# A window-attention and graph-expert kernel: the first layer norm's statistics move from VectorE to GpSimd

## The chip, the cores and the metric

The kernel runs on one core of a Trainium2 chip. The metric is the device time of one execution in microseconds (us). The reader meets five engines: TensorE (PE in the profile, its weight loads PEld), VectorE (DVE), ScalarE (ACT), GpSimd (POOL) and SyncE (SP), which here only issues DMAs.

## What is computed

`x` holds 32 images of 32 x 32 tokens with 128 channels. The reference is, cut down:

```python
def reference(x, ...):
    x = x + conv(ln_c(x))          # two rounds of 8x8-window attention, the second shifted by 4; ln_c: eps 1e-6, over channels
    t = x.reshape(B, H * W, C)
    return t + ffn(ln_t(t))        # ln_t: eps 1e-5; ffn: graph attention over 524288 edges gives router scores,
                                   # top 2 of 4 experts, each a 128 -> 256 -> 128 gelu network
def ln_c(v, eps=1e-06):
    m = mean(v, axis=-1); s = var(v, axis=-1)
    return (v - m) / sqrt(s + eps)
```

The change concerns the mean and variance in `ln_c` alone. Beside the attention, the kernel sorts the 524288 edges (and the 32768 self loops) by destination node, since the graph part walks them in that order.

## The kernel before

Three parts run one after another: `attention` (the window attention, both layer norms, and the sort of the edges in between), `edges` (the graph part and the experts) and `combine`. The change lies in `attention`.

`attention` goes through steps `n` from -2 to 36, each of eight slots `j` (`PAIRS` is 8). In step `n` the first attention round works on image `n` (stream A) and the second on image `n - 2` (stream B). Every engine runs its own list, written out by these loops; semaphores tie the lists together, and each engine takes its instructions strictly in the order written.

In each slot VectorE first takes the row maxima of the scores out of the PSUM banks and subtracts them (`less_maximum`, L1096 and L1098). Every second slot it scales attention outputs (`normalised_output`, L1082 and L1085). In slot 4 it runs `bn_stats` over the eight 128 x 128 tiles of the input image `n + 2` (`statistics(0, ...)`, L980), after a wait for that image's DMA. In slots 6 and 7 it adds the residual (L1065) and runs `bn_stats` over the sum (`statistics(1, ...)`), for the second layer norm. What is left of each slot is filled with min and max operations of the sort (L991 and L996, L992 and L997), which read two operands from SBUF and write one. How many of them stand in each slot is decided ahead of time by `place_sort`, from the spare time that `spare(slot)` gives: `SLOT_US`, less what the other work of the slot is taken to cost.

GpSimd has two tasks per step. `deviation(0, n + 2)` turns the six numbers that `bn_stats` left for each row of the input image into a mean and a factor (fifteen instructions on 128 x 8 elements, L557 to L571), then `deviation(1, n - 3)` does the same for the sum. `link` makes GpSimd wait for its own last instruction. ScalarE normalises the input image in slots 1 and 2 of the next step (`head_normalised`, L688), which needs `deviation(0)`'s result; PE turns it in slot 3. SyncE loads the next input image (`load_x`, L435) once ScalarE has read the one before, since there is one buffer `xin`.

The names in rows: `attn_xin` is the input image, `attn_st` what `bn_stats` writes, `attn_nw` the 128 x 8 numbers of `deviation`, `attn_keys` the keys that are sorted, `attn_score` the PSUM banks with scores, `attn_S` and `attn_mx` the scores less their maximum and the maxima.

Of the kernel before, what the change touches and what calls it, by code (L numbers as in the profile page):

```python
# [21 lines left out]
ALU = mybir.AluOpType  # L22
# [3 lines left out]
P = 128  # L26
# [201 lines left out]
IMAGES = 32  # L228
SIDE = 32
TOKENS = SIDE * SIDE  # L230
TILES = TOKENS // P
# [24 lines left out]
def attention(nc, x, w_qkv, b_qkv, w_o, b_o, w_gat, att_src, att_dst, edge_index, x2_out, tnT_out, node_rows, sorted_keys):  # L256
# [8 lines left out]
    with ExitStack() as ctx:  # L265
        def sb(name, shape, dt=F32):
            return ctx.enter_context(nc.sbuf_tensor("attn_" + name, shape, dt))
# [4 lines left out]
        def sem(name):  # L272
            return ctx.enter_context(nc.semaphore("attn_" + name))
# [35 lines left out]
        att = [sb(f"att{h}", [P, PAIRS // 2, 2, P]) for h in range(2)]  # L309
        rsum = [sb(f"rsum{i}", [P, OUT_SLOTS, 2 * HEADS]) for i in range(2)]  # L310
        attT = [sb(f"attT{s}", [P, BANK]) for s in range(2)]
        st6 = [sb(f"st6{i}", [P, TILES, 6]) for i in range(2)]
        nw = [sb(f"nw{i}", [P, 8, TILES]) for i in range(2)]

        score_bank = ps("score", [P, 2, BANK])
# [9 lines left out]
        s_xin = sem("s_xin")  # L325
# [16 lines left out]
        s_x2st = sem("s_x2st")  # L342
        s_tst = sem("s_tst")
        s_hst = sem("s_hst")
        s_moment = [sem("s_momentf"), sem("s_momentc")]
        s_dev = sem("s_dev")
        s_dst = sem("s_dst")
        s_src = sem("s_src")
# [16 lines left out]
               "FT0": -1, "FT1": -1, "Ao1": 1, "Bo1": 3, "Ap1": 1, "Bp1": 3, "Ak0": -1, "Aq0": -1, "CH0": 5,  # L365
               "Bk0": 1, "Bq0": 1, "CZ0": 3, "CZ1": 3, "Ao0": 0, "Bo0": 2, "CT0": 4, "CT1": 4, "A": 0, "B": 2}
        FIRST_STEP, LAST_STEP = -2, IMAGES + 5
        SLOT_US = 8.05

        def spare(slot):  # L370
            k, j = divmod(slot, PAIRS)
            n = k + FIRST_STEP
            if n < 0:
                return 3.0 if n == -1 and j > 0 else 0.0
            two = LAG["B"] <= n < IMAGES
            busy = (2.5 if two else 1.5) + 0.8
            busy += {4: 3.6, 6: 3.2, 7: 1.8}.get(j, 0.0)
            return SLOT_US - (0.0 if two else 1.5) - busy

        def mask_of(j, e):  # L380
# [136 lines left out]
        def _(pool):  # L517
# [27 lines left out]
            def link(ins):  # L545
                ins.then_inc(s_dev, 1)
                deviations[0] += 1
                pool.wait_ge(s_dev, deviations[0])

            def deviation(k, m):  # L550

                v, half, y, h, shift, gap, square, total = (nw[k][:, i, :] for i in range(8))
                eps = (EPS_LN, EPS_TOKEN)[k]
                (mean0, sum0), (mean1, sum1) = ((st6[k][:, :, 3 * i + 1], st6[k][:, :, 3 * i + 2]) for i in range(2))

                pool.wait_ge(s_moment[k], (1, 2)[k] * (m + 1))
                pool.tensor_tensor(shift, mean0, mean1, ALU.add)  # L557
                pool.tensor_tensor(total, sum0, sum1, ALU.add)
                link(pool.tensor_tensor(gap, mean0, mean1, ALU.subtract))
                pool.tensor_scalar(total, total, 1.0 / P, eps, ALU.mult, ALU.add)  # L560
                link(pool.tensor_tensor(square, gap, gap, ALU.mult))
                link(pool.tensor_scalar(square, square, 0.25, None, ALU.mult))
                link(pool.tensor_tensor(v, total, square, ALU.add))
                pool.tensor_scalar(half, v, -0.5, None, ALU.mult)
                link(pool.tensor_scalar(shift, shift, -0.5, None, ALU.mult))
# [355 lines left out]
        def _(dve):  # L921
# [53 lines left out]
            def statistics(k, src, tiles, m):  # L975
                if m > 0:

                    dve.wait_ge(s_stat[k], m)
                for j in tiles:
                    last = dve.bn_stats(st6[k][:, j, :], src[:, j, :])  # L980
                last.then_inc(s_moment[k], 1)

            def sorting():

# [116 lines left out]
            for n in steps:  # L1101
                for j in range(PAIRS):
                    if streams(n):
                        less_maximum(n, j)
                    sorts = sort_operations.get((n - FIRST_STEP) * PAIRS + j, 0)
                    k, i = later(n, j, 3)
                    if streams(k) and i % OUT_SLOTS == OUT_SLOTS - 1:

                        for _ in range(sorts // 2):
                            next(sort)  # L1110
                        sorts -= sorts // 2
                        normalised_output(k, i + 1 - OUT_SLOTS)
                    if j == 4 and 0 <= n + 2 < IMAGES:
                        dve.wait_ge(s_xin, 16 * (n + 2) + 16)
                        statistics(0, xin, range(TILES), n + 2)
                    if j == 6 and active("CZ0", n):
                        residual(n)
                        statistics(1, x2, range(0, TILES // 2), n - LAG["CZ0"])
                    if j == 7 and active("CZ0", n):
                        statistics(1, x2, range(TILES // 2, TILES), n - LAG["CZ0"])  # L1120
# [783 lines left out]
```

## Time and profile before

| what | us |
|---|---|
| median of 3 runs | 7942.87 (7937.85 to 7949.43) |
| the profiled execution | 7936.93 |
| its span in the trace | 7935.2 |
| start of `attention` to the first score read by VectorE | 0 to 58 |
| rest of `attention` with the sort | 58 to 1988 |
| `edges` | 1988 to about 7500 |
| `combine` | about 7500 to 7935 |

The median is 5.9 us above the profiled execution. An instruction's time in a row is from its start to its end; consecutive instructions of VectorE overlap by some 0.08 us, so the distance between starts is a little less than the time in the row. A row of GpSimd also includes time in which the instruction stood waiting for its operands.

### The profile page before, as it was taken

What the parts mean: (1) busy time and instruction counts of PE and PEld (TensorE: products, weight loads), DVE (VectorE), ACT (ScalarE), POOL (GpSimd) and SP (SyncE); (2) the same over time, 40 slices, a digit from 0 to 9 for tenths busy, and PEclk for the clock granted to TensorE, in tenths of its full rate; (3) what the DMA queues carried; (4) which work ended last, traced back from release to release, by engine and by line L of the source; (5) the groups of instructions that cost most, each with busy time, mean ns of one, the idle gap of its engine ahead of it and who ended that gap; (6) DMA issues with size and microseconds to landing.
All of it is one profiled execution on the core that took longest, in us unless ns stands there. A gap on an engine that the chain in (4) does not pass through costs nothing. (4 is left out here: it accounts for less than half of the span.)

```text
span 7935.2 us, 104157 instructions
## 1 busy us (share of the span) xinstructions
PE 4179.4 (53%) x31501; PEld 2289.3 (29%) x31501; DVE 4967.3 (63%) x14677; ACT 2166.5 (27%) x3953; POOL 4989.8 (63%) x5600
## 2 busy tenths in 40 slices
PE   5889999997454354344344345445345435434200
PEld 3566666665122122122122112112112212212100
DVE  9999999998454554554454455455455455455368
ACT  4777777775001011001001001001001100100045
POOL 3232222222777777777777777777777777777674
PEclk9999999998556556556556556656555655655555
DMA  1122222212111111111121111121111111111268
GB/s 50 55 59 59 57 58 58 61 54 67 42 33 33 38 38 33 34 43 33 33 44 33 33 44 33 33 44 33 33 44 33 33 41 36 33 33 44 80 201 269
DMA packets 503707, 419.05 MB, mean 53 GB/s; under 512 B 160530, under 2 KB 400194, under 8 KB 502722
## 3 DMA queue, kind: packets, MB, share of 16 engines
q1 hardware_dynamic: 355698, 356.82, 14.2%
q0 software_dynamic: 147552, 56.96, 7.3%
q8 instruction: 187, 3.06, 0.2%
q14 instruction: 270, 2.21, 0.1%
HBM read 203.37 MB, written 176.45 MB: 48 GB/s over the span
## 5 line engine op out<-in xcount | busy, mean ns | idle before, releaser
L1574 POOL DMA_INDIRECT edge_G<-node_rows,edge_src x4352 | 4154.3, 955 | 1326.5 <-issue 1326.5
L1623 PE MATMUL edge_cbank<-edge_ohh,edge_ohl 128*128 128x256 bf16 x4096 | 1415.1, 394 | 2946.9 <-DVE edge_ohh L1391 2874.5
L1623 PEld LDWEIGHTS edge_cbank<-edge_ohh,edge_ohl 128*128 128x128 bf16 x4096 | 425.9, 104 | 3929.4 <-DVE edge_ohh L1391 3756.9
L1391 DVE TENSOR_SCALAR edge_ohh<-edge_iob,edge_dlf 128x256 bf16<-128x256 bf16 x4096 | 1194.0, 298 | 0.1
L1390 DVE TENSOR_SCALAR edge_ohl<-edge_iob,edge_dlf 128x128 bf16<-128x128 bf16 x4096 | 1085.9, 266 | 14.8 <-DVE edge_dlf L1384 14.3
L1599 ACT ACTIVATE edge_hid<-edge_hbank,edge_b1c 128x512 f32<-128x512 f32 x512 | 351.8, 687 | 2489.9 <-PE edge_hbank L1630 2489.9
L1349 DVE COPY edge_O<-edge_O 128x24 f32<-128x24 f32 x64 | 12.4, 193 | 1531.4 <-DMA edge_G<-node_rows,edge_src 1531.4
L557 POOL TENSOR_TENSOR attn_nw<-attn_st 128x8 f32<-128x8 f32 x64 | 81.1, 1267 | 1343.2 <-DVE attn_st L980 1343.2
L1403 DVE TENSOR_TENSOR edge_yo<-edge_ybank,edge_b2r 128x512 f32<-128x512 f32 x256 | 177.1, 692 | 942.4 <-PE edge_ybank L1639 942.4
L1602 ACT ACTIVATE edge_w<-edge_w 128x272 f32<-128x272 f32 x64 | 27.5, 429 | 2408.5 <-DVE edge_w L1363 2408.5
L1630 PE MATMUL edge_hbank<-edge_xt,edge_w 128*128 128x512 f32 x1024 | 585.8, 720 | 1.2 <-ACT edge_hid L1599 1.2
L1639 PE MATMUL edge_ybank<-edge_w,edge_hid 128*128 128x128 f32 x4096 | 474.0, 277 | 54.4 <-ACT edge_hid L1599 54.4
L1639 PEld LDWEIGHTS edge_ybank<-edge_w,edge_hid 128*128 128x128 f32 x4096 | 462.2, 192 | 107.0 <-issue 100.6
L991 DVE TENSOR_TENSOR attn_keys<-attn_keys 128x1024 f32<-128x1024 f32 (+1 forms) x340 | 476.8, 1402 | 6.5 <-DVE attn_keys L996 0.5
L996 DVE TENSOR_TENSOR attn_keys<-attn_keys 128x1024 f32<-128x1024 f32 (+1 forms) x340 | 476.4, 1401 | 0.0
L860 PE MATMUL attn_score<-attn_km,attn_qT 64*64 64x256 f32 x4096 | 291.7, 397 | 100.5 <-DVE attn_S L1098 92.3
L1096 DVE TENSOR_REDUCE attn_mx<-attn_score 128x16 f32<-128x1024 f32 (+1 forms) x272 | 314.1, 1155 | 43.8 <-PE attn_score L865 24.2
L1098 DVE TENSOR_TENSOR attn_S<-attn_score,attn_mx 128x1024 f32<-128x1024 f32 (+1 forms) x272 | 316.0, 1162 | 9.3
L1765 POOL DMA_INDIRECT comb_srow<-state_rows,end_index x256 | 263.4, 1029 | 87.2 <-issue 77.7
L731 ACT ACTIVATE attn_pT<-attn_turn 128x1024 f32<-128x1024 f32 (+1 forms) x272 | 264.9, 974 | 164.0 <-PE attn_turn L879 162.6
L894 PE MATMUL attn_out<-attn_vx,attn_pT 128*64 128x34 f32 x8192 | 296.2, 227 | 14.1 <-DVE attn_att L1085 14.1
L1630 PEld LDWEIGHTS edge_hbank<-edge_xt,edge_w 128*128 128x128 f32 x1024 | 200.4, 228 | 340.2 <-ACT edge_hid L1599 254.4
(244 smaller groups left out, 6448.5 us busy)
## 6 DMA issues: line engine op xcount, KB each, us to landing
edge_G<-node_rows,edge_src POOLq DMA_INDIRECT x4352, 2.4
expert_out<-edge_yo SPq DMA_DIRECT2D x64, 1024.0 KB
comb_ye<-expert_out SPq DMA_DIRECT2D x32, 2048.0 KB, 13.6
state_rows<-edge_O SPq DMA_DIRECT2D x64, 816.0 KB, 3.5
attn_km<-attn_kT SPq DMA_DIRECT2D x1024, 32.0 KB, 2.0
attn_xin<-in_x SPq DMA_DIRECT2D x32, 512.0 KB, 4.2
attn_xres<-in_x SPq DMA_DIRECT2D x32, 512.0 KB, 5.0
x_rows<-attn_x SPq DMA_DIRECT2D x32, 512.0 KB, 3.1
```

Of the source, the lines that this page charges most:

```text
L894: last = pe.matmul(out_bank[e * WTOK:(e + 1) * WTOK, j % OUT_SLOTS, c:c + VW], pT[j % 2][:, st, g, e * WTOK:(e + 1) * WTOK], vx[st][:, 2 * ...
L991: return dve.tensor_tensor(out, a, b, ALU.min)
L996: return dve.tensor_tensor(out, a, b, ALU.max)
L1096: dve.tensor_reduce(top, scores, AX_X, ALU.max).then_inc(s_mx, 1)
L1098: dve.tensor_tensor(S[j % RING_S][:, :, lo:hi, :, :].rearrange("p a s h k -> p a (s h) k"), scores, top.unsqueeze(3).to_broadcast([P, 2, ( ...
L1390: dve.tensor_scalar(ohl[:, t % RING, :], iob[:, 0:P], dlf[:, 0, t:t + 1], None, ALU.is_equal)
L1391: dve.tensor_scalar(ohh[:, t % RING, :], iob[:, :], dlf[:, 1, t:t + 1], None, ALU.is_equal).then_inc(s_oh, 1)
L1574: pool.indirect_dma_start(G[b][:, t, :], None, node_rows, bass.IndirectOffsetOnAxis(ap=src[b][:, t:t + 1], axis=0)).then_inc(s_g[b][2 * t ...
L1599: act.activation(hid[:, k, :], hbank[k % 2][:, :], ACT.Gelu, bias=b1c[:, k:k + 1]).then_inc(s_ge, 1)
L1623: pe.matmul(cbank[b][:, 0:HI], ohl[:, t % RING, :], ohh[:, t % RING, :], start=(t == 0), stop=(t == HC - 1)).then_inc(s_ohp, 1)
L1630: pe.matmul(hbank[k % 2][:, :], w1[:, k // HB, (k % HB) * P:(k % HB + 1) * P], xt[b][:, :], start=True, stop=True).then_inc(s_l1, 1)
L1639: last = pe.matmul(ybank[t % 2][:, x * P:(x + 1) * P], hid[:, x * HB + h, t * P:(t + 1) * P], w2[:, x, h, :], start=(h == 0), stop=(h == H ...
```

## The change

For the input image, the statistics no longer come from VectorE. `deviation(0, m)` on GpSimd waits for the image's DMA itself, adds the 128 channels by halves (512 sums per partition, then 256, and so on down to 8), subtracts the mean from the image, squares the result, and adds by halves again: 25 instructions in place of 15. VectorE keeps `bn_stats` for the sums (`statistics(tiles, m)`), and loses the eight of slot 4. `SLOT_US` goes from 8.05 to 7.6 and slot 4 is no longer charged 3.6 in `spare`.

```diff
-        SLOT_US = 8.05
+        SLOT_US = 7.6
@@ spare
-            busy += {4: 3.6, 6: 3.2, 7: 1.8}.get(j, 0.0)
+            busy += {6: 3.2, 7: 1.8}.get(j, 0.0)
@@ gpsimd
+            def summed(out, src):
+
+                size = P // 2
+                while size:
+                    dst = folded[:, :, 0:size] if size > 1 else out.unsqueeze(2)
+                    link(pool.tensor_tensor(dst, src[:, :, 0:size], src[:, :, size:2 * size], ALU.add))
+                    src, size = folded, size // 2
+
@@ deviation
+                if k == 0:
+                    pool.wait_ge(s_xin, 16 * m + 16)
+                    summed(total, xin)
+                    link(pool.tensor_scalar(shift, total, -1.0 / P, None, ALU.mult))
+                    link(pool.tensor_tensor(apart[:, :, :], xin[:, :, :], shift.unsqueeze(2).to_broadcast([P, TILES, P]), ALU.add))
+                    link(pool.tensor_tensor(apart[:, :, :], apart[:, :, :], apart[:, :, :], ALU.mult))
+                    summed(total, apart)
+                    link(pool.tensor_scalar(v, total, 1.0 / P, eps, ALU.mult, ALU.add))
+                    link(pool.tensor_scalar(half, v, -0.5, None, ALU.mult))
@@ vector
-                    if j == 4 and 0 <= n + 2 < IMAGES:
-                        dve.wait_ge(s_xin, 16 * (n + 2) + 16)
-                        statistics(0, xin, range(TILES), n + 2)
```

VectorE's list in slot 4 of step 17, from one reading of scores to the next, before (the keys' operations are the sort):

```order
L1096 TENSOR_REDUCE attn_mx<-attn_score 128x16 [waits attn_s_pt,attn_s_sc]
L1098 TENSOR_TENSOR attn_S<-attn_score,attn_mx 128x1024 [waits attn_s_mx]
L1082 RECIPROCAL attn_rsum<-attn_out 128x32 [waits attn_s_full1,attn_s_full0,attn_s_pv]
L1085 TENSOR_TENSOR attn_att<-attn_out,attn_rsum 128x512 [waits attn_s_recip]
L980 BN_STATS attn_st<-attn_xin 128x6 [waits attn_s_statf,attn_s_xin]
L980 BN_STATS attn_st<-attn_xin 128x6 x7
L991 TENSOR_TENSOR attn_keys<-attn_keys 128x2x512 [waits attn_s_sort]
```

And the same slot now:

```order
L1116 TENSOR_REDUCE attn_mx<-attn_score 128x16 [waits attn_s_pt,attn_s_sc]
L1118 TENSOR_TENSOR attn_S<-attn_score,attn_mx 128x1024 [waits attn_s_mx]
L1011 TENSOR_TENSOR attn_keys<-attn_keys 128x4x256 [waits attn_s_sort]
L1102 RECIPROCAL attn_rsum<-attn_out 128x32 [waits attn_s_full1,attn_s_full0,attn_s_pv]
L1105 TENSOR_TENSOR attn_att<-attn_out,attn_rsum 128x512 [waits attn_s_recip]
L1016 TENSOR_TENSOR attn_keys<-attn_keys 128x4x256
L1011 TENSOR_TENSOR attn_keys<-attn_keys 128x8x128 [waits attn_s_sort]
```

The eight `bn_stats` are gone from the slot, and it holds three operations of the sort instead of one; slots 0 and 2 hold three instead of four. A step holds 24 of them before and now.

GpSimd's list at its first image, before (`attn_nw<-attn_st` reads what VectorE left):

```order
L557 TENSOR_TENSOR attn_nw<-attn_st 128x8 [waits attn_s_momentf,attn_s_c]
L558 TENSOR_TENSOR attn_nw<-attn_st 128x8
L559 TENSOR_TENSOR attn_nw<-attn_st 128x8
L560 TENSOR_SCALAR attn_nw<-attn_nw 128x8 [waits attn_s_dev]
L561 TENSOR_TENSOR attn_nw<-attn_nw 128x8
```

And now, from the same place in its list:

```order
L557 TENSOR_TENSOR attn_folded<-attn_xin 128x512 [waits attn_s_xin,attn_s_c]
L557 TENSOR_TENSOR attn_folded<-attn_folded 128x8x32 [waits attn_s_dev]
L557 TENSOR_TENSOR attn_folded<-attn_folded 128x8x16 [waits attn_s_dev]
L557 TENSOR_TENSOR attn_folded<-attn_folded 128x8x8 [waits attn_s_dev]
L557 TENSOR_TENSOR attn_folded<-attn_folded 128x8x4 [waits attn_s_dev]
L557 TENSOR_TENSOR attn_folded<-attn_folded 128x8x2 [waits attn_s_dev]
L557 TENSOR_TENSOR attn_nw<-attn_folded 128x8 [waits attn_s_dev]
L567 TENSOR_SCALAR attn_nw<-attn_nw 128x8 [waits attn_s_dev]
L568 TENSOR_TENSOR attn_apart<-attn_xin,attn_nw 128x1024 [waits attn_s_dev]
L569 TENSOR_TENSOR attn_apart<-attn_apart 128x1024 [waits attn_s_dev]
L557 TENSOR_TENSOR attn_folded<-attn_apart 128x512 [waits attn_s_dev]
```

The wait for VectorE's moments became a wait for the image's DMA, and instructions on 512 and 1024 elements per partition stand where all had eight. The lists of PE and ScalarE differ only in the slots of the sort's own transposes, and SyncE's is the same.

## Rows read from the trace of the kernel before

**Rows 1.** Stretches: us, busy of each engine (instructions), PE clock, DMA share, GB/s

```profile
58.00:1988.00 1930.00, 1706.31 (x22224) 1195.77 (x22224) 1831.82 (x2151) 1406.57 (x2522) 536.64 (x951) 0.97 0.21 57
1026.55:1084.64 58.09, 54.36 (x716) 38.24 (x715) 55.09 (x68) 46.29 (x85) 16.34 (x30) 1.00 0.21 58
```

**Rows 2.** Groups of VectorE in one step, 1026.55 to 1084.64: busy, mean ns, idle

```profile
L996 DVE TENSOR_TENSOR attn_keys<-attn_keys 128x1024 f32<-128x1024 f32 x12 | 14.6, 1220 | 0.0
L991 DVE TENSOR_TENSOR attn_keys<-attn_keys 128x1024 f32<-128x1024 f32 x12 | 14.6, 1218 | 0.1
...
L980 DVE BATCH_NORM_STATS2 attn_st<-attn_xin 128x6 f32<-128x128 f32 x9 | 1.9, 277 | 0.0
```

**Rows 3.** Groups of VectorE over ten steps, 900 to 1480: reading the scores

```profile
L1096 DVE TENSOR_REDUCE attn_mx<-attn_score 128x16 f32<-128x1024 f32 x81 | 98.6, 1218 | 11.8 <-PE attn_score L860 8.2 <-PE attn_score L865 3.5
```

**Rows 4.** Timeline of VectorE around the statistics: start us, us, line, operation

```profile
1026.55 1.64 DVE L980 BATCH_NORM_STATS2 attn_st<-attn_xin 128x6 f32<-128x128 f32 x8
1028.10 1.21 DVE L991 TENSOR_TENSOR attn_keys<-attn_keys 128x1024 f32<-128x1024 f32 x1
...
1031.62 1.22 DVE L996 TENSOR_TENSOR attn_keys<-attn_keys 128x1024 f32<-128x1024 f32 x1
1032.87 1.23 DVE L991 TENSOR_TENSOR attn_keys<-attn_keys 128x1024 f32<-128x1024 f32 x1
1034.01 1.22 DVE L996 TENSOR_TENSOR attn_keys<-attn_keys 128x1024 f32<-128x1024 f32 x1
```

**Rows 5.** Timeline of GpSimd at the same time

```profile
1028.27 1.11 POOL L557 TENSOR_TENSOR attn_nw<-attn_st 128x8 f32<-128x8 f32 x1 [28.23 <-DVE attn_st L980]
1029.34 0.20 POOL L558 TENSOR_TENSOR attn_nw<-attn_st 128x8 f32<-128x8 f32 x1
...
1031.46 1.67 POOL L566 TENSOR_TENSOR attn_nw<-attn_nw,attn_minus_half 128x8 f32<-128x8 f32 x1
1033.21 0.95 POOL L567 TENSOR_TENSOR attn_nw<-attn_nw 128x8 f32<-128x8 f32 x1
```

**Rows 6.** Timeline of VectorE, first 8 us

```profile
3.94 1.73 DVE L932 TENSOR_SCALAR attn_mi<-attn_mi 128x64 int32<-128x64 int32 x1
...
6.00 1.63 DVE L936 CAST attn_ones<-attn_ident 128x128 bf16<-128x128 f32 x1
...
7.59 0.29 DVE L938 TENSOR_SCALAR attn_masks<-attn_mi 128x64 bf16<-128x64 int32 x1
```

**Rows 7.** Timeline of GpSimd, the same 8 us

```profile
3.71 3.84 POOL L531 MEMSET attn_vx<- 128x2176 f32 x2
```

**Rows 8.** Groups of GpSimd before 15 us: its larger instructions

```profile
L540 POOL MEMSET attn_km<- 128x4096 f32 x2 | 7.0, 3512 | 0.0
L531 POOL MEMSET attn_vx<- 128x2176 f32 x2 | 3.8, 1954 | 0.1
...
L521 POOL TENSOR_SCALAR_AFFINE_SELECT attn_ident<-attn_ident 128x128 f32<-128x128 f32 x1 | 0.3, 292 | 0.0
```

**Rows 9.** Timeline of the start, four engines

```profile
24.90 0.58 POOL L571 TENSOR_TENSOR attn_nw<-attn_nw 128x8 f32<-128x8 f32 x1
...
41.40 1.13 PE L860 MATMUL attn_score<-attn_km,attn_qT 64*64 64x256 f32 x8 [5.57 <-DMA attn_km<-attn_kT]
...
46.57 4.38 POOL L557 TENSOR_TENSOR attn_nw<-attn_st 128x8 f32<-128x8 f32 x1 [21.09 <-DVE attn_st L980]
...
57.87 0.68 DVE L1096 TENSOR_REDUCE attn_mx<-attn_score 128x8 f32<-128x512 f32 x1
...
64.80 1.65 ACT L688 ACTIVATE attn_normed<-attn_xin,attn_nw 128x128 f32<-128x128 f32 x4 [4.86 <-POOL attn_nw L571]
```

**Rows 10.** Timeline of SyncE's queue and ScalarE: one image is loaded, and normalised

```profile
1014.91 0.58 SPq L435 DMA_DIRECT2D attn_xin<-in_x  x1
...
1060.89 1.64 ACT L688 ACTIVATE attn_normed<-attn_xin,attn_nw 128x128 f32<-128x128 f32 x4
```

**Rows 11.** The page's section on DMA issues: KB each, us to landing

```profile
attn_xin<-in_x SPq DMA_DIRECT2D x32, 512.0 KB, 4.2
```

More of the change, by code:

```diff
@@ L311, in attention @@
         attT = [sb(f"attT{s}", [P, BANK]) for s in range(2)]
-        st6 = [sb(f"st6{i}", [P, TILES, 6]) for i in range(2)]
+        st6 = sb("st6", [P, TILES, 6])
+        apart = sb("apart", [P, TILES, P])
+        folded = sb("folded", [P, TILES, P // 2])
         nw = [sb(f"nw{i}", [P, 8, TILES]) for i in range(2)]
@@ L344, in attention @@
         s_hst = sem("s_hst")
-        s_moment = [sem("s_momentf"), sem("s_momentc")]
+        s_moment = sem("s_moment")
         s_dev = sem("s_dev")
@@ L553, in deviation @@
                 eps = (EPS_LN, EPS_TOKEN)[k]
[L554 to L565, printed above, removed]
+                if k == 0:
[7 more added lines that the diff above has]
+                    link(pool.tensor_scalar(half, v, -0.5, None, ALU.mult))
+                else:
+                    (mean0, sum0), (mean1, sum1) = ((st6[:, :, 3 * i + 1], st6[:, :, 3 * i + 2]) for i in range(2))
+                    pool.wait_ge(s_moment, 2 * (m + 1))
+                    pool.tensor_tensor(shift, mean0, mean1, ALU.add)
+                    pool.tensor_tensor(total, sum0, sum1, ALU.add)
+                    link(pool.tensor_tensor(gap, mean0, mean1, ALU.subtract))
+                    pool.tensor_scalar(total, total, 1.0 / P, eps, ALU.mult, ALU.add)
+                    link(pool.tensor_tensor(square, gap, gap, ALU.mult))
+                    link(pool.tensor_scalar(square, square, 0.25, None, ALU.mult))
+                    link(pool.tensor_tensor(v, total, square, ALU.add))
+                    pool.tensor_scalar(half, v, -0.5, None, ALU.mult)
+                    link(pool.tensor_scalar(shift, shift, -0.5, None, ALU.mult))
@@ L973, in make_keys, with statistics @@
                 dve.tensor_scalar(rows, rows, NODE_BITS, None, ALU.logical_shift_left).then_inc(s_loops, 1)
-            def statistics(k, src, tiles, m):
+            def statistics(tiles, m):
                 if m > 0:
-                    dve.wait_ge(s_stat[k], m)
+                    dve.wait_ge(s_stat[1], m)
                 for j in tiles:
-                    last = dve.bn_stats(st6[k][:, j, :], src[:, j, :])
-                last.then_inc(s_moment[k], 1)
+                    last = dve.bn_stats(st6[:, j, :], x2[:, j, :])
+                last.then_inc(s_moment, 1)
             def sorting():
@@ L1112, in _ @@
                         normalised_output(k, i + 1 - OUT_SLOTS)
-                    if j == 4 and 0 <= n + 2 < IMAGES:
-                        dve.wait_ge(s_xin, 16 * (n + 2) + 16)
-                        statistics(0, xin, range(TILES), n + 2)
                     if j == 6 and active("CZ0", n):
                         residual(n)
-                        statistics(1, x2, range(0, TILES // 2), n - LAG["CZ0"])
+                        statistics(range(0, TILES // 2), n - LAG["CZ0"])
                     if j == 7 and active("CZ0", n):
-                        statistics(1, x2, range(TILES // 2, TILES), n - LAG["CZ0"])
+                        statistics(range(TILES // 2, TILES), n - LAG["CZ0"])
                     if n == -1 and j == 0:
```

## The prediction

> **What bounds the kernel now.** I read the stretches first, then the stretch that the change touches. `attention` with the sort runs from 58 to 1988 us, and VectorE is busy 1831.82 of those 1930.00 us, more than any other engine [rows 1]. One step of the steady part, from one `bn_stats` of an input image to the next, takes 58.09 us, and VectorE is busy for 55.09 of them, PE for 54.36, GpSimd for 16.34 [rows 1]. VectorE's idle time is small and has one name: over ten steps its readings of the scores stood 11.8 us in wait of PE, 1.2 us a step [rows 3]. So VectorE sets the pace, PE is close behind it, and the rest of the kernel (`edges`, `combine`) does not see the change. What is taken off VectorE in a step is worth its full time up to a few us; what is put onto it costs the same.
>
> **What VectorE loses.** The eight `bn_stats` of an input image run from 1026.55 to the next instruction's start at 1028.10 [rows 4], which is 1.55 us in a step. There are 32 images, so the most that this can give is 32 x 1.55 = 50 us, 0.6% of the kernel. Nothing else leaves VectorE: the step still holds 24 sort operations, twelve of each line [rows 2]. The new `SLOT_US` with the charge of slot 4 gone only deals them out anew: before, five slots with 4.75 us of spare time and three with 1.15, 1.55 and 2.95 make 29.4 us; now six with 4.3 and two with 1.1 and 2.5 make 29.4 too. Slots come out more even, which could save at most the 1.2 us a step that VectorE waits for PE [rows 3]; PE, at 54.36 of 58.09 us [rows 1], leaves it little more. I take this as nothing, and keep plus or minus 1 us a step for the range.
>
> **What GpSimd gets.** Per image, two sums by halves of 512 + 256 + 128 + 64 + 32 + 16 + 8 = 1016 elements per partition each, and two instructions on 1024: 4080 elements with two operands. The trace has no GpSimd instruction of that kind above eight elements, so the price per element is bounded by the nearest rows [rows 8]. From below: the two MEMSETs give (3512 - 1954) / (4096 - 2176) = 0.81 ns per element for a write that reads nothing. From above: AFFINE_SELECT reads one operand, 292 ns for 128 elements, 2.28 ns each with its start in it, and two operands could cost it twice, 4.6 ns. I take AFFINE_SELECT, the only one that reads more than eight elements, less about 0.1 us of start: 1.5 ns; and for the second operand one more pass at MEMSET's rate: 1.5 + 0.8 = 2.3, rounded to 2.2 ns. 4080 x 2.2 = 9.0 us per image in which GpSimd reads SBUF.
>
> **What that does to VectorE.** Sort operations are VectorE instructions with both operands in SBUF, and the rows show that they and GpSimd's reads do not go on together. GpSimd's L557 starts at 1028.27, when a sort operation has just begun at 1028.10 (it ends at 1029.31), and lasts 1.11 us where its neighbour L558 takes 0.20; L567, 0.95 us from 1033.21, ends at 1034.16, just after the sort operation from 1032.87 ends at 1034.10 [rows 4, 5]. So far it is GpSimd that waits. Its instructions on eight elements are too short to show the other direction: the sort operation behind L567 takes its usual 1.22 us. But the start of the kernel shows VectorE in the waiting place: L932 takes 1.73 us on 64 elements and L936 1.63 us on 128, where L938 takes 0.29 on 64 [rows 6]. All that time GpSimd is in two MEMSETs, 3.71 to 7.55 [rows 7], of 1.95 us each [rows 8]; L932 ends at 5.67 and L936 at 7.63, as they end. These are other kinds of instruction, but it is VectorE that stands until GpSimd is through.
>
> The Trainium skill, SBUF — State Buffer, "SBUF: two separate sides", says that VectorE and GpSimd share one pair of ports, that an instruction of VectorE with two SBUF inputs and one of GpSimd that reads SBUF cannot hold it together, and that whoever starts first keeps it for the whole instruction. The rows above agree in one direction for this pair of kinds, and in the other only for MEMSET. GPSIMD Engine Reference, "Performance versus the Vector engine", gives 4497 ns for a float32 add of 2048 elements on GpSimd; by that, an estimate of 2.2 ns per element, the sum below would be the same. No row here has such an add.
>
> I take it that the lock works both ways. Sort operations are 24 x 1.14 us (the distance of starts, 1032.87 to 1034.01) plus about 0.1 us before every second one, 28.7 of 58.09 us, a share of 0.49 [rows 1, 2, 4]. So of GpSimd's 9.0 us about 0.49 x 9.0 = 4.4 us meet a sort operation that is ready and must wait. Of these I let 0.5 us vanish in the wait for PE. Net per step: 4.4 - 0.5 - 1.55 = +2.35 us. Steps 2 to 29 have a `deviation(0)` beside both streams: 28 x 2.35 = +66 us.
>
> **The start.** GpSimd's first `deviation` ends at 25.5 us, the first scores start on PE at 41.40 and last 1.13 us, and VectorE, which has been sorting, reads them only at 57.87: 15.3 us of cover [rows 9]. The second `deviation` shows what a busy VectorE does to a GpSimd chain: one instruction alone stands 4.38 us, and fifteen small ones take from 46.57 to 64.80, 1.2 us each, with ScalarE idle 4.86 us at the end [rows 9]. The first chain now has 25 instructions. Three are through by about 18; the other 22 at 1.2 us are 27 us, the large ones among them add about 6, and VectorE's longest operations at that time another 6: the end is near 57, 32 later than before. The scores come at 42.5 + 32 = 75, and VectorE, which gains 1.55 and loses some 6 to the lock, is ready at 62. It reads them at 75 in place of 57.87: +17 us. The second and third images, whose steps are short (one stream), pay again, some 5 us each, as ScalarE waits longer than its 4.86. Together +27 us, with 0 to 45 as ends (0 if GpSimd is let in at once).
>
> **What stays covered.** In the steady part the image is asked for at 1014.91 [rows 10] and lands 4.2 us later [rows 11], at about 1019; ScalarE needs the numbers at 1060.89 [rows 10]. That is 41 us for a chain of 9.0 us of reading and 25 instructions. At worst each waits for a whole sort operation, 25 x 1.2 = 30 us, and the power function adds 1.67 [rows 5]: 41 us. At half of that it takes 26. So ScalarE should not wait, and `deviation(1)`, queued behind on GpSimd, starts about when it does now.
>
> **Sum.** +66 + 27 = +93 us on the profiled execution of 7936.9 us, 8029.9. That execution stands 5.9 us under the median of the runs, so the forecast for the median is 8029.9 + 5.9, about 8036 us. Its own range: at 1.6 ns (two passes at MEMSET's rate) the net is 0.49 x 6.5 - 2.05 = +1.2 a step, 33 us, and with 15 for the start 7991; at 3.0 ns (two of 1.5) 0.49 x 12.2 - 2.05 = +3.9, 110 us, and with 45 for the start 8098.
>
> **Rivals.**
> - Only GpSimd gives way. For it: each sort operation in the rows takes 1.22 us, whether GpSimd waits or not [rows 4, 5]. Against: VectorE stood behind MEMSET [rows 6, 7]. VectorE then keeps its 1.55 us, 28 x 1.55 = 43, and the start costs 27, since GpSimd's long chain there is shown: 7943 - 16 = 7927.
> - The same, and the start is hidden, if GpSimd's larger instructions slip in as fast as its small ones do with VectorE elsewhere: the full 50 us, 7893. Decided by whether the first scores still come before VectorE's list reaches them, 15 us of cover. Against it: the 18 us of the second chain [rows 9]. This and the one before are the outcomes on the other side.
> - The lock is real but the elements are cheap, at MEMSET's 0.81 ns: 4080 x 0.81 = 3.3 us, 1.6 us of delay against 1.55 saved; only a start of 15 to 20 us is left, about 7960. Against: no row has an instruction that reads two operands at that price.
>
> **How the numbers follow.** The forecast has 0.70, only GpSimd giving way 0.14, cheap elements 0.09, everything hidden 0.07. A measurement tells 0.2%, 16 us, from no change. Faster: all of the last and half of the second, 0.14. Same: the other half of the second and a part of the third (a start near 15), 0.11. Slower: the forecast and the rest of the third, 0.75. The range leaves out the fastest rival, the low half of the second and what lies above the forecast's upper end: 7925 to 8098.
>
> **What would show it.** In the new profile the L557 group on 512 elements and L568 and L569 on 1024 should take at least 1.1 and 2.2 us, more where they wait. Sort operations should show times well above 1.22 us, or gaps before them that end with GpSimd: 100 to 130 us in all over the stretch. The step should be about 60.4 us instead of 58.1, and VectorE's first reading of scores should come near 75 us. If sort operations keep 1.22 us throughout, the lock has only one direction and the first rival holds; if the 1024-element instructions take under 1 us, the third. A step above 62 us with ScalarE idle ahead of L688 would mean that GpSimd's chain has outgrown its 41 us, which I have not priced beyond the upper end.

## The result and the profile after

| | us |
|---|---|
| before, median of 6 runs | 7943.19 (7937.85 to 7949.43) |
| after, median of 6 runs | 8039.53 (8029.43 to 8042.28) |
| ratio, 95% interval | 1.0120 [1.0107, 1.0133] |
| after, the profiled execution | 8053.14 (span 8051.4) |

The change costs 96 us. The profiled execution of after lies 13.6 us above the median of its runs, so times per step read from its rows are somewhat too long.

The groups of the sort on VectorE over the whole of `attention`, first before, then after (busy us, mean ns, idle; the two lines have moved from L991 and L996 to L1011 and L1016):

```profile
L991 DVE TENSOR_TENSOR attn_keys<-attn_keys 128x1024 f32<-128x1024 f32 x282 | 344.1, 1220 | 5.6 <-DVE attn_keys L996 0.5
L996 DVE TENSOR_TENSOR attn_keys<-attn_keys 128x1024 f32<-128x1024 f32 x282 | 344.0, 1220 | 0.0
L991 DVE TENSOR_TENSOR attn_keys<-attn_keys 128x2048 f32<-128x2048 f32 x56 | 128.1, 2287 | 0.8
L996 DVE TENSOR_TENSOR attn_keys<-attn_keys 128x2048 f32<-128x2048 f32 x56 | 127.8, 2283 | 0.0
```

```profile
L1011 DVE TENSOR_TENSOR attn_keys<-attn_keys 128x1024 f32<-128x1024 f32 x282 | 383.7, 1361 | 7.6
L1016 DVE TENSOR_TENSOR attn_keys<-attn_keys 128x1024 f32<-128x1024 f32 x282 | 377.1, 1337 | 0.0
L1011 DVE TENSOR_TENSOR attn_keys<-attn_keys 128x2048 f32<-128x2048 f32 x56 | 141.5, 2527 | 0.6
L1016 DVE TENSOR_TENSOR attn_keys<-attn_keys 128x2048 f32<-128x2048 f32 x56 | 138.0, 2464 | 0.0
```

The same operations take 72.7 us more on 1024 elements and 23.6 more on 2048. How that comes about is seen where VectorE's slot 5 meets GpSimd's sums. The timeline of after, VectorE and then GpSimd (start us, us, line, operation); before, each such operation took 1.22 us [rows 4]:

```profile
1048.35 2.50 DVE L1016 TENSOR_TENSOR attn_keys<-attn_keys 128x1024 f32<-128x1024 f32 x1
1050.88 2.19 DVE L1011 TENSOR_TENSOR attn_keys<-attn_keys 128x1024 f32<-128x1024 f32 x1
1052.99 1.75 DVE L1016 TENSOR_TENSOR attn_keys<-attn_keys 128x1024 f32<-128x1024 f32 x1
1054.78 1.36 DVE L1011 TENSOR_TENSOR attn_keys<-attn_keys 128x1024 f32<-128x1024 f32 x1
```

```profile
1047.87 1.89 POOL L569 TENSOR_TENSOR attn_apart<-attn_apart 128x1024 f32<-128x1024 f32 x1
1049.84 2.14 POOL L557 TENSOR_TENSOR attn_folded<-attn_apart 128x512 f32<-128x512 f32 x1
1052.06 4.88 POOL L557 TENSOR_TENSOR attn_folded<-attn_folded 128x256 f32<-128x256 f32 x5
```

They take turns. L569 ends at 1049.76, and the sort operation issued at 1048.35 ends 1.09 us later, at 1050.85. L557, issued at 1049.84, ends 1.13 us after that, at 1051.98; the next sort operation ends 1.09 us after L557, at 1053.07. Four sort operations lose 2.92 us in this one slot. GpSimd's own prices, from the tile's instructions (min, median and max ns):

```profile
L557 POOL TENSOR_TENSOR attn_folded<-attn_xin x32: 1261/1987/3399, 15.7 to 1813.2; 128x512 f32<-128x512 f32 x32
L568 POOL TENSOR_TENSOR attn_apart<-attn_xin,attn_nw x32: 1893/1895/3897, 25.5 to 1820.2; 128x1024 f32<-128x1024 f32 x32
```

The start, against [rows 9]: the end of GpSimd's first chain, VectorE's first reading of scores, and ScalarE's second and third image:

```profile
56.76 1.06 POOL L591 TENSOR_TENSOR attn_nw<-attn_nw 128x8 f32<-128x8 f32 x1
```

```profile
74.92 0.69 DVE L1116 TENSOR_REDUCE attn_mx<-attn_score 128x8 f32<-128x512 f32 x1 [13.70 <-PE attn_score L880]
```

```profile
91.57 1.65 ACT L708 ACTIVATE attn_normed<-attn_xin,attn_nw 128x128 f32<-128x128 f32 x4 [12.86 <-POOL attn_nw L591]
...
132.42 1.65 ACT L708 ACTIVATE attn_normed<-attn_xin,attn_nw 128x128 f32<-128x128 f32 x4 [5.75 <-POOL attn_nw L591]
```

The steady part, as sixteen steps of before and of after, each from VectorE's first score reading of one step to that of the step sixteen later (the columns of [rows 1]):

```profile
647.30:1561.44 914.14, 850.99 (x11262) 599.81 (x11262) 878.57 (x1056) 717.24 (x1300) 258.40 (x479) 1.00 0.21 59
```

```profile
699.18:1670.45 971.27, 874.24 (x11262) 614.82 (x11261) 920.27 (x929) 720.25 (x1298) 470.00 (x633) 0.97 0.20 55
```

That is 57.13 us a step before and 60.70 after. VectorE's busy time rose, though eight instructions a step left it. PE does the same work in 23 us more, at a clock of 0.97 in place of 1.00, which nothing in the prediction accounts for. PE's waits for VectorE grew from 6.9 us to 42.6 over the sixteen steps, 36 us; these two, less 1.4 us of waits for ScalarE that fell away, make up the 57 us by which the stretch is longer. The longest of these waits, before and after (us in total, times, longest us):

```profile
PE attn_score L860 <- DVE attn_S L1098: 3.5, 8, 0.6
```

```profile
PE attn_score L880 <- DVE attn_S L1118: 31.3, 26, 2.4
```

### The profile page after: what moved, and what is told of

Same layout as the page of the kernel before. It is cut to its first block and busy times, and to the rows that moved or that the text cites. A ratio compares the mean times of both kernels' runs of the same rounds, so it can differ in the third digit from the quotient of the medians.

```text
span 8051.4 us, 104189 instructions
## 1 busy us (share of the span) xinstructions
PE 4219.4 (52%) x31501; PEld 2315.8 (29%) x31501; DVE 5031.8 (62%) x14421; ACT 2170.8 (27%) x3953; POOL 5432.8 (67%) x5920
## 5 line engine op out<-in xcount | busy, mean ns | idle before, releaser
L1011 DVE TENSOR_TENSOR attn_keys<-attn_keys 128x1024 f32<-128x1024 f32 (+1 forms) x340 | 529.7, 1558 | 8.2
L1016 DVE TENSOR_TENSOR attn_keys<-attn_keys 128x1024 f32<-128x1024 f32 (+1 forms) x340 | 519.6, 1528 | 0.0
L557 POOL TENSOR_TENSOR attn_folded<-attn_xin 128x512 f32<-128x512 f32 x32 | 63.1, 1972 | 630.5 <-DMA attn_xin<-in_x 630.5
L899 PE MATMUL attn_turn<-attn_ident,attn_S 128*128 128x128 f32 x2048 | 303.3, 293 | 0.0
```

Source lines behind the costliest of these rows:

```text
L1011: return dve.tensor_tensor(out, a, b, ALU.min)
L1016: return dve.tensor_tensor(out, a, b, ALU.max)
```

## The experiments

The table gives for each kernel the ratio to before, the difference of medians (each against executions of before from the same round), and three numbers a step, worked out from the trace over the same sixteen steps: the distance between VectorE's first score readings; what the sort operations on 1024 elements took beyond 1.22 us each; and VectorE's waits.

| kernel | ratio, 95% interval | us over before | us a step | sort beyond 1.22 | waits |
|---|---|---|---|---|---|
| before | | | 57.13 | 0 | 1.42 |
| after | 1.0120 [1.0107, 1.0133] | +96 | 60.70 | 3.91 | 2.43 |
| e1_reads | 1.0023 [1.0014, 1.0032] | +19 | 57.28 | 0.92 | 0.69 |
| e2_writes | 1.0005 [0.9996, 1.0015] | +5 | 57.07 | 0 | 1.37 |
| e5_reads_early | 1.0096 [1.0081, 1.0112] | +80 | 59.65 | 3.17 | 0.92 |
| e3_old_deal | 1.0085 [1.0071, 1.0098] | +67 | 58.50 | 3.23 | 1.15 |
| e10_deal_only | 1.0031 [1.0019, 1.0043] | +25.5 | 58.01 | 0 | 2.07 |
| e6_start | 1.0095 [1.0080, 1.0111] | +75 | 60.38 | 3.89 | 2.11 |
| e4_pieces | 1.0072 [1.0059, 1.0086] | +59 | 57.24 | 0.88 | 1.96 |
| e8_no_reads | 0.9977 [0.9968, 0.9987] | -17 | 56.90 | 0 | 2.35 |
| e9_no_reads_old_deal | 0.9984 [0.9974, 0.9993] | -13 | 56.88 | 0 | 2.49 |
| e7_all | 0.9998 [0.9989, 1.0007] | -3 | 57.09 | 0.86 | 1.91 |
| e11_timed | 0.9998 [0.9989, 1.0007] | -3 | 56.91 | 0.13 | 2.40 |

### Reads or writes: e1_reads and e2_writes

The kernel before, with GpSimd's added work on scratch data behind its own `deviation(0)`, from step 2 on; e2 writes as many elements twice and reads none.

```diff
+            def more():
+                for _ in range(2):
+                    src, size = apart, P // 2
+                    while size:
+                        link(pool.tensor_tensor(folded[:, :, 0:size], src[:, :, 0:size], src[:, :, size:2 * size], ALU.add))
+                        src, size = folded, size // 2
+                    link(pool.tensor_tensor(apart[:, :, :], apart[:, :, :], apart[:, :, :], ALU.mult))
...
                     deviation(0, n + 2)
+                    if n >= 2:
+                        more()
```

> The kernel before, with VectorE's statistics, deal of the sort and GpSimd's chains as they were; only, in steps 2 to 29 GpSimd afterwards also adds and squares a scratch tile (two sums by halves and two squares of 1024, 4080 elements of two operands, the amount that the change adds), whose result nobody reads or waits for. Theory A, a reading GpSimd instruction holds up VectorE's two-operand sort operations: the changed kernel's sort operations are some 96 us longer in all, 3 us an image, so 28 x 3 = +84 us, about 8027 (8005 to 8060). Theory B, the change costs because ScalarE or PE gets GpSimd's longer chain late: nothing waits for this work, so 7943 within 16 us.

> As the one with reads, but the extra work of steps 2 to 29 is MEMSETs of the same scratch tiles: 8160 elements that are written and none read, at 0.81 ns 6.6 us an image. Theory A, it is the reading that excludes VectorE's two-operand operations: 7943 within 16 us, and sort operations of 1.22 us. Theory A2, any GpSimd instruction that touches SBUF holds them up: 0.49 x 6.6 = 3.2 us a step, 28 x 3.2 = +90 us, about 8033.

The sort's groups over `attention`, e1 and then e2:

```profile
L1009 DVE TENSOR_TENSOR attn_keys<-attn_keys 128x1024 f32<-128x1024 f32 x282 | 357.5, 1268 | 0.0
L1004 DVE TENSOR_TENSOR attn_keys<-attn_keys 128x1024 f32<-128x1024 f32 x282 | 348.7, 1236 | 5.6 <-DVE attn_keys L1009 0.5
```

```profile
L1006 DVE TENSOR_TENSOR attn_keys<-attn_keys 128x1024 f32<-128x1024 f32 x282 | 343.9, 1220 | 5.6 <-DVE attn_keys L1011 0.5
L1011 DVE TENSOR_TENSOR attn_keys<-attn_keys 128x1024 f32<-128x1024 f32 x282 | 343.5, 1218 | 0.0
```

GpSimd's reads lengthen sort operations, its writes don't, though e2's MEMSETs stand beside sort operations for 3.0 us a step: the lock has both directions, and for these operations it is the reading that takes it. The Trainium skill, SBUF — State Buffer, "Who interferes with whom", says just this: a VectorE instruction with two SBUF inputs contends with a GpSimd instruction that reads SBUF, and not with one that only writes it; the trace agrees (1268 against 1218 ns). But neither theory's number came out: 19 us, where the lock was to cost 84 and its absence nothing. The slots tell why. e1's reads ran behind `deviation(0)`, in slots 6 and 7 (0.73 and 0.15 us of the 0.92), and the changed kernel's in slots 3 to 5.

### The same reads at another place: e5_reads_early

e1, with the scratch reads ahead of `deviation(0)`, as soon as the image has landed.

```diff
-                    deviation(0, n + 2)
                     if n >= 2:
+                        pool.wait_ge(s_xin, 16 * (n + 2) + 16)
                         more()
+                    deviation(0, n + 2)
```

> As the run with extra reads (the kernel before, whose results stay as they were, plus 4080 two-operand elements that nobody waits for, in steps 2 to 29), but GpSimd does them before its own chain, as soon as the input image has landed, which is where the changed kernel has its chain: slots 3 to 5, with up to four sort operations in a row, in place of slots 6 and 7, where VectorE mostly does other things. Theory A1, a collision needs a sort operation that is ready while GpSimd reads, so the place decides: about 3.2 us a step as in the changed kernel with the old deal, 28 x 3.2 = +90 us over the kernel before (60 to 110). Theory A2, the price hangs on the amount of reading alone: the same +20 us as with the reads in slots 6 and 7.

It cost 80 us, four times e1's price for the same instructions. The place decides: of the 3.17 us a step, slots 3 and 5, with 4.75 us of spare time each for the sort, have 1.54 and 1.43, and slot 4, in which `bn_stats` stands in place of sort operations, 0.20.

### The deal of the sort: e3_old_deal and e10_deal_only

e3 is the changed kernel with the old numbers for `spare`; e10 is the kernel before with the new ones, and nothing else.

```diff
e3_old_deal, against after
-        SLOT_US = 7.6
+        SLOT_US = 8.05
...
-            busy += {6: 3.2, 7: 1.8}.get(j, 0.0)
+            busy += {4: 3.6, 6: 3.2, 7: 1.8}.get(j, 0.0)
```

> The changed kernel with the old table of spare time (SLOT_US 8.05, slot 4 charged 3.6), so that the sort's operations stand in the slots as they did before. My prediction took the new deal as nothing, within 1 us a step: 8040 within 16 us. The rival: VectorE's waits for PE's scores grew from 11.8 to 20.4 us over ten steps, and if the new deal is what did it, the old one gives back 0.9 us a step, 28 x 0.9 = 25 us, about 8014.

> The kernel before with only the new table of spare time (SLOT_US 7.6, slot 4 not charged), VectorE keeping bn_stats in slot 4. If the new deal by itself costs waits for PE in slots 0 and 1, as in the run without reading (where slot 1 took 7.78 us in place of 7.55 and slot 0 gave back only 0.47 for the sort operation that left it), about 1 us a step: +28 us over the kernel before (12 to 40). If it does so only beside GpSimd's reading, no change, within 12 us.

The two totals are alike (25.5 us by e10; after less e3 is 1.0120 - 1.0085, 0.35% or 28 us), but they are not made of the same. No sort operation takes longer in e10, so there it is not the lock. Between e3 and after the lock grows too, from 3.23 to 3.91 us a step, 19 us in 28 steps: the new deal puts two more sort operations into slot 4, where GpSimd reads, and there they lose 2.10 us a step in place of 0.41. With the new numbers slot 4 of e10 lasts 8.52 us on average in place of 6.06, as more sort operations stand beside the `bn_stats` that this kernel still has; in after it lasts 9.03, with the lock's delays in the place of `bn_stats`. What a step then does is in e10's stretches, four steps in a row:

```profile
892.48:954.29 61.81, 55.76 (x711) 39.19 (x711) 55.53 (x66) 45.94 (x85) 19.05 (x37) 0.97 0.21 60
954.29:1011.28 56.99, 53.49 (x732) 38.11 (x732) 55.20 (x66) 45.03 (x82) 13.24 (x23) 1.00 0.22 62
1011.28:1072.06 60.78, 53.64 (x681) 37.60 (x678) 55.36 (x67) 44.41 (x80) 19.05 (x38) 0.97 0.19 53
1072.06:1129.05 56.99, 53.76 (x710) 38.08 (x710) 55.21 (x67) 45.54 (x85) 14.96 (x23) 1.00 0.22 61
```

Of e10's sixteen steps four have a clock of 0.97 (61.81, 60.78, 59.84 and 59.96 us). The other twelve take (928.22 - 242.39) / 12 = 57.15 us each, as before's 57.13. So the loss of these sixteen steps, 14 us, stands in the four in which PE was granted its lower clock for a while. The lower clock is the smaller part of it: PE's busy time is 3.4 us above before's (854.43 against 850.99), its waits for VectorE 11.4 (18.3 against 6.9). The section on the hardware comes back to it.

### The start: e6_start

The changed kernel, with VectorE's `bn_stats` for the first four images.

```diff
-                if k == 0:
+                if k == 0 and m >= 4:
                     pool.wait_ge(s_xin, 16 * m + 16)
                     summed(total, xin)
...
+                    if j == 4 and 0 <= n + 2 < 4:
+                        dve.wait_ge(s_xin, 16 * (n + 2) + 16)
...
+                            last = dve.bn_stats(st6f[:, t, :], xin[:, t, :])
```

> The changed kernel, but VectorE's bn_stats serve the first four images as before; GpSimd's long chain begins with the fifth. If the start costs what the trace shows, VectorE reads the first scores near 57 us in place of 75 and the next images no longer pay either: 25 us less than the changed kernel, +73 us over the kernel before (60 to 85). If the delay of the start is hidden later, no change: +97.

VectorE reads the first scores at 58.02 us again:

```profile
58.02 0.68 DVE L1118 TENSOR_REDUCE attn_mx<-attn_score 128x8 f32<-128x512 f32 x1
```

The kernel is 75 us over before in place of 96, so the start is worth about 20. Two intervals of 0.0013 to 0.0016 to either side lie in that difference, some 16 us.

### Smaller pieces: e4_pieces

The changed kernel, with GpSimd's instructions on 1024, 512 and 256 elements cut into pieces of 128.

```diff
-                    link(pool.tensor_tensor(dst, src[:, :, 0:size], src[:, :, size:2 * size], ALU.add))
+                    some = min(TILES, P // size)
+                    for t in range(0, TILES, some):
+                        c = slice(t, t + some)
+                        link(pool.tensor_tensor(dst[:, c], src[:, c, 0:size], src[:, c, size:2 * size], ALU.add))
...
```

> The changed kernel with GpSimd's instructions on 1024, 512 and 256 elements cut into pieces of 128, each with its own wait for the piece before; the same elements are read. If a sort operation waits for the GpSimd instruction that is under way and no longer, a piece holds it for at most 0.3 us and GpSimd then waits a whole sort operation, so most of the reading moves to times at which VectorE reads scores: of 3 us an image some 1.2 are left, 28 x 1.8 = 50 us less, about 7990 (7965 to 8015). If only the sum of the reading counts, it stays at 8040 or gets longer with the added instructions, up to 8060.

In the steady part the lock nearly goes: 0.88 us a step in place of 3.91, and 57.24 us. The start pays for it: there VectorE runs one long sort operation after another, and a piece waits behind each. Eight pieces of L576 take 12.76 us, 1.6 each, where after's one L569 took 3.82 at this place. The first scores are read ten us later still. GpSimd's row of the pieces, and VectorE's first reading:

```profile
44.20 12.76 POOL L576 TENSOR_TENSOR attn_apart<-attn_apart 128x128 f32<-128x128 f32 x8
```

```profile
84.83 0.69 DVE L1123 TENSOR_REDUCE attn_mx<-attn_score 128x8 f32<-128x512 f32 x1 [25.72 <-PE attn_score L887]
```

By step 3 this kernel is 63 us behind before, and at the end of the sort 64 (2029.98 against 1966.22): all of its loss lies in the start. Against after 50 us less was expected and 37 came (96 less 59), near it by luck: the steps gained more than was expected, and the loss at the start was not expected at all.

### What taking VectorE's work away is worth: e8 and e9

The changed kernel without the statistics of the input on either engine; e9 has the old deal too.

```diff
-                    summed(total, xin)
...
-                    link(pool.tensor_scalar(v, total, 1.0 / P, eps, ALU.mult, ALU.add))
+                    pool.memset(shift, 0.0)
+                    link(pool.memset(v, 1.0))
```

> The changed kernel without GpSimd's statistics of the input image: shift is set to zero and the variance to one, and only the short rest of the chain runs, so that neither VectorE nor GpSimd works them out (this part of the computation is left out). It shows what the eight bn_stats and the new deal are worth by themselves. If VectorE's time comes back in full, 32 x 1.55 = 50 us less than the kernel before; if the new deal costs 1 us a step in waits for PE whether or not GpSimd reads, about 50 - 28 = 22 us less.

> The changed kernel without the statistics of the input image on either engine (left out: shift is zero, the variance one), with the old deal of the sort. If the new deal is what eats the gain of the run without reading (-17 us), slot 4 is 1.5 us shorter and the others keep their length: 28 x 1.5 = 42 us less than the kernel before (35 to 50). If PE sets the pace of the slots that VectorE now reaches sooner, part of it comes back as waits for PE: the version with pieces and the old deal lost 0.5 us of it in slot 6, which would leave 28 x 1.0 = 28 us (20 to 34).

With the lock and the start gone, and 1.55 us a step off VectorE, the kernel gains 13 us (e9), not the 43 to 50 that 1.55 us a step come to. e9's sixteen steps, and its waits of VectorE in `attention` (us in total, times, longest us):

```profile
638.26:1548.38 910.12, 849.08 (x11254) 598.69 (x11254) 856.58 (x929) 716.57 (x1300) 207.49 (x383) 1.00 0.21 59
```

```profile
DVE attn_mx L1112 <- PE attn_score L881: 34.7, 29, 6.3
DVE attn_x L1081 <- PE attn_misc L828: 25.8, 25, 1.5
DVE attn_mx L1112 <- PE attn_score L876: 22.0, 22, 3.5
```

The same three waits of the kernel before:

```profile
DVE attn_mx L1096 <- PE attn_score L865: 24.2, 18, 6.3
DVE attn_mx L1096 <- PE attn_score L860: 18.9, 21, 3.5
DVE attn_x L1065 <- PE attn_misc L812: 10.3, 13, 1.5
```

VectorE's busy time fell by 878.57 - 856.58 = 22 us over sixteen steps, the stretch by only 4. The rest turned into waits for PE: 82.5 us in `attention` in place of 53.4. By slots, slot 4 is 1.41 us shorter in e9 (4.65 in place of 6.06), and slots 5 and 6 are 1.14 longer (7.52 and 8.06 in place of 7.26 and 7.18). PE's side tells why. Its waits for ScalarE come to 49 to 51 us over the sixteen steps in before, in after and in e9 alike, its waits for VectorE to 6.9 us in before and 4.7 in e9. So before, PE hardly waited for VectorE, 0.43 us a step, and that is about all that a shorter list of VectorE could give: VectorE was the busier engine, but PE, with its waits for ScalarE, set the pace.

e8 comes to 56.90 us a step and e9 to 56.88, so the deal costs nothing either once neither `bn_stats` nor GpSimd's reads fill slot 4.

### Everything mended: e7_all and e11_timed

e7 puts together e3's deal, e4's pieces and e6's first images, and takes the mean of squares less the square of the mean. e11 also holds GpSimd's two passes back to slots in which VectorE does little of the sort.

```diff
e7_all, against after (beside the edits of e3, e4 and e6)
-                    link(pool.tensor_tensor(apart[:, :, :], xin[:, :, :], shift.unsqueeze(2).to_broadcast([P, TILES, P]), ALU.add))
-                    link(pool.tensor_tensor(apart[:, :, :], apart[:, :, :], apart[:, :, :], ALU.mult))
+                        link(pool.tensor_tensor(apart[:, c], xin[:, c], xin[:, c], ALU.mult))
...
e11_timed, against e7
                     pool.wait_ge(s_xin, 16 * m + 16)
+                    pool.wait_ge(s_mx, (m - 2) * PAIRS + 5)
                     summed(total, xin)
...
+                    pool.wait_ge(s_mx, (m - 2) * PAIRS + 7)
```

> A version that might beat both: GpSimd's reading in pieces of 128 elements, the old deal of the sort, VectorE's statistics for the first four images, and the variance as the mean of squares less the square of the mean (one instruction of 1024 elements less, 3056 elements read instead of 4080). From the run with pieces, +59 us, of which the trace has 63 in the first four steps: -4 in the steady part with the new deal. The old deal took 1.2 us a step of waits away, 28 x 1.2 = 34, and a quarter less reading 0.2 a step: about -35 us against the kernel before (-50 to -5). If the waits that the new deal seemed to cause belong to the lock, about 0.

> The version with everything (pieces of 128 elements, old deal, VectorE for the first four images, mean of squares; -3 us), with GpSimd's reading moved to where VectorE reads scores: its first sum waits for slot 4's row maxima, its squares and the second sum for slot 6's. If the place of the reading decides, the 0.86 us a step by which sort operations are longer there fall to about 0.3, 28 x 0.55 = 15 us, about -18 us against the kernel before (-30 to -8). If the later chain makes ScalarE wait in slot 1, it is slower than that version, 0 to +40.

Neither is faster than before; 35 and 18 us less were expected. e11 nearly gets rid of the lock (0.13 us a step, with 3056 of the 4080 elements still read) and arrives at 56.91 us a step, where e8 and e9 stand too. So 56.9 is what a step takes, with three different lists of VectorE, when VectorE is no longer the one that is late; before stood 0.25 us above it. What taking the work off VectorE could bring here is what e8 and e9 show, 17 and 13 us; no version that does the work reached it. e11 is 9.80 us behind e9 where the sixteen steps begin (648.06 against 638.26). Most of it comes at one place in step 3, the first with a long chain of GpSimd: ScalarE waits for the chain, and VectorE's next reading of scores waits 7.70 us for PE.

```profile
206.26 1.65 ACT L718 ACTIVATE attn_normed<-attn_xin,attn_nw 128x128 f32<-128x128 f32 x4 [6.47 <-POOL attn_nw L601]
```

## Why the prediction was right, and where it was not

It said 8036, and 8039.5 was measured. The total came out because terms that were off cancelled.

- **The lock works both ways: right.** e1 against e2 shows it, and the rival by which only GpSimd gives way (7927) falls, as does the one by which everything is hidden (7893).
- **The price per element: nearly right, but the start of each instruction was left out.** 2.2 ns was taken. In e1 the sums take 460 ns for 128 elements, 322 for 64 and 255 for 32 on average, some 2.1 ns for each further element and 0.18 us of start. The shortest L568 takes 1893 ns for 1024 elements, 1.85 ns each (its second operand is one number for each 128 elements), and the shortest L557 1261 ns for 512, 2.46 each with the start. L568 was to take at least 2.2 us and did not; its median is 1.90. The shortest of each size add up to 10.6 us an image, where 9.0 was said. The figure in the Trainium skill, GPSIMD Engine Reference, "Performance versus the Vector engine", 4497 ns for an add of 2048 elements, agrees with the sums here: 0.18 us and 2048 x 2.1 ns make an estimate of 4.5 us. The rival with cheap elements (0.81 ns) falls.
- **The lock's cost, "4.4 us" less "0.5" in waits: too high.** With the old deal e5 shows 3.17 us of longer sort operations and 0.50 us of waits that vanish (1.42 to 0.92). Over its 28 steps it cost 80 us, where the term made 28 x 3.9 = 109. The changed kernel itself shows 3.91, with the deal's part in it, and its waits grew. The share of sort operations over a whole step, 0.49, is not what GpSimd meets: e1 and e5 give 19 and 80 us for the same reads, by the slots in which they lie, and e5's 3.17 are 0.30 of 10.6 us. Over all of `attention` the sort took 96 us longer in the two groups shown, and 100 to 130 was said.
- **"VectorE sets the pace" and "What is taken off VectorE in a step is worth its full time up to a few us": failed.** It was worth 13 us alone (e9), not 43, as only 0.25 us a step was to be had: the prediction went by busy time and by VectorE's waits, and did not ask how long PE waited for VectorE (0.43 us a step). Beside the lock it is worth more, since VectorE is then the late one: e5 and e3 have the same reads and the same deal, and e3, without `bn_stats`, takes 1.15 us a step less, with 25.3 us of PE's waits for VectorE over the sixteen steps in place of 42.1.
- **The deal, "I take this as nothing": failed.** It cost 28 us by e3, the lock's growth in slot 4 among them, and 25 by e10, beside `bn_stats`; beside neither (e8 against e9) it cost nothing. The prediction counted the spare time of all slots and found 29.4 us in both tables, but did not ask what one long slot does to PE.
- **The start: right.** The chain ends at 57.82 (57 was said), VectorE reads the first scores at 74.92 (75), 17.05 us later than before. ScalarE then waited 12.86 and 5.75 us for GpSimd; by step 2 after is 24.5 us behind, and e6 puts the whole at about 20 us, where 27 was taken.
- **The cover of GpSimd's chain in the steady part: right.** ScalarE waits for GpSimd only at the first images.

The sum again, from runs: the reads 80 (e5), the start 20 (after less e6), the deal 28 (after less e3), together 128; what is left to the 96 measured, -32, is put down to the removed `bn_stats` beside the lock, and 28 x 1.15 = 32 from the traces of e5 and e3 gives the same. Each of the three is uncertain by 12 to 16 us, so that the -32 is by some 25, and the agreement is better than it had to be. The prediction had 109, 27, 0 and -43. The step of about 60.4 us also came out (60.70) for this reason, and because 58.09, one step, stood for a mean of 57.13. One sum is a little off: the net of the range's lower end, 0.49 x 6.5 - 2.05, is 1.14 and not 1.2.

## What to carry to other kernels

Before pricing what comes off the busiest engine, ask how long the others wait for it: VectorE was busy 96% of the step and PE 93%, but PE waited for VectorE only 0.43 us a step, and of 1.55 us only 0.25 was to be had. A lock between two engines is priced at its place, by what the other engine does in just those microseconds, and it can be avoided by place (e11) or by smaller pieces (e4), but a gain needs something to win behind it. A table that moves work between slots is a change of its own, to be run alone: the sum over slots can stay the same while one slot grows and its neighbours wait.

## What the runs showed of the hardware that was not expected

PE's granted clock fell more often in the kernels in which VectorE keeps PE waiting (6.9 us over the sixteen steps in before, 18.3 in e10, 42.6 in after), though the waits alone do not tell how often: e5, with 42.1 us, has three steps at 0.97. In before the sixteen steps have a clock of 1.00 but for one of 0.97; in after only five have 1.00. Those five take 58.41, 58.42, 61.01, 58.40 and 58.00 us, 58.85 on average, the other eleven (971.27 - 294.24) / 11 = 61.55. One of the eleven by slots, slots 3 to 7 (the columns of [rows 1]):

```profile
1091.00:1099.86 8.86, 8.55 (x117) 6.71 (x118) 8.79 (x7) 7.43 (x16) 5.92 (x4) 1.00 0.40 119
1099.86:1109.37 9.51, 7.07 (x75) 4.54 (x74) 9.41 (x9) 6.79 (x14) 8.87 (x9) 1.00 0.01 2
1109.37:1116.64 7.27, 5.75 (x52) 4.18 (x53) 7.07 (x7) 2.00 (x3) 6.62 (x9) 0.62 0.23 45
1116.64:1125.78 9.14, 8.55 (x67) 5.01 (x64) 6.70 (x13) 3.69 (x6) 1.40 (x6) 0.74 0.13 31
1125.78:1132.98 7.20, 6.56 (x81) 4.76 (x80) 5.49 (x9) 5.67 (x11) 3.52 (x9) 1.00 0.39 132
```

And PE in the first three of these slots (start us, us, line, operation; idle before, and what ended it, in brackets):

```profile
1095.51 1.09 PE L880 MATMUL attn_score<-attn_km,attn_qT 64*64 64x256 f32 x16
1096.54 1.09 PE L899 MATMUL attn_turn<-attn_ident,attn_S 128*128 128x128 f32 x8
...
1102.38 1.09 PE L880 MATMUL attn_score<-attn_km,attn_qT 64*64 64x256 f32 x16 [1.60 <-DVE attn_S L1118]
...
1105.45 1.13 PE L914 MATMUL attn_out<-attn_vx,attn_pT 128*64 128x34 f32 x32 [0.84 <-DVE attn_att L1105]
...
1111.89 1.99 PE L880 MATMUL attn_score<-attn_km,attn_qT 64*64 64x256 f32 x16 [1.52 <-DVE attn_S L1118]
...
1114.02 1.97 PE L899 MATMUL attn_turn<-attn_ident,attn_S 128*128 128x128 f32 x8
```

In the long slot 4 PE waits for VectorE twice, 1.60 and 0.84 us, and at the start of slot 5 once more, 1.52; behind that the same matmuls take 1.99 and 1.97 us in place of 1.09, which is the lower of the two levels (1.2 GHz in place of 2.4). VectorE then stands in wait of PE: slot 6 lasts 9.14 us, with VectorE busy for 6.70 of them. e10's first step above has the same order of things, two slots later:

```profile
942.92 1.25 PE L842 MATMUL attn_misc<-attn_ident,attn_keys 128*128 128x128 f32 x8 [1.91 <-DVE attn_x L1065]
...
945.84 1.97 PE L879 MATMUL attn_turn<-attn_ident,attn_S 128*128 128x128 f32 x8
```

So in these steps a few us in which PE waits for VectorE are paid a second time in the next slots. That the waits come first is what these rows show; that they are the cause is argued from them and from e10, where the deal alone brought both, and no run held the one while it changed the other. Nor do such waits always come first: in the one such step of before PE is at its lower clock from 1320.20 on, with no wait for VectorE above 0.6 us in that step until then, and the step took 57.82 us.

```profile
1320.20 1.93 PE L860 MATMUL attn_score<-attn_km,attn_qT 64*64 64x256 f32 x16
```

The lock lets the two engines take turns, instruction by instruction (the timeline of slot 5 above), and what it costs VectorE does not go by how much GpSimd reads in all: with pieces of 128 elements e4 reads as much as after does, and VectorE loses 0.88 us a step in place of 3.91. How much of that is the length of an instruction and how much the place is not told apart, as the pieces, which wait in turn, also spread into slots 6 and 7.

Left open: whether PE's waits for VectorE bring the lower clock, and whether a step could go below 56.9 us if ScalarE answered PE sooner.
